# A transformer block with an NF4-quantized feed-forward part: ScalarE's decode passes, VectorE's second unit and the second norm's modulation sums placed elsewhere

## The edit

In attention ScalarE's passes begin at steps 0 and 6 of a group, not 4 and 11. VectorE's second unit of a group leaves the places between the last maxima: two of its instructions stand after all nine maxima and the third after `place_max`. One modulation tile, not three, is summed in each group; the 16 tiles of the second norm (CB and SB) are summed after the last stashed units, ahead of `x1`, and their loads, but for the first four, stand in GpSimd's queue behind the late tiles of Wo. The gate and up scalings of tile 9 move from ahead of `x1` to behind the second norm, with its whole decode. The feed-forward part begins with a stashed tile, and the division of ScalarE's passes over its steps is computed with a further bound.

```diff
@@ -99,13 +99,14 @@
 MOD_TILES = [m * KD + t for m in MOD_ORDER for t in range(KD)]
 FIRST_MODS = KD
 MOD_RING = 4
-MODS_OF_GROUP = (3,) * NKV
-MODS_BEFORE_X1 = 2 * KD + sum(MODS_OF_GROUP)
+MODS_OF_GROUP = (1,) * NKV
+MODS_BEFORE_X1 = 2 * KD + sum(MODS_OF_GROUP) + 2 * KD
 FIRST_LATE_MOD = 6
 
 
 G, U, DN = range(3)
 STASHED = 9
+FED_FIRST = 1
 DIRECT = NF - STASHED
 UNITS = 3 * NF
 STASH_UNITS = 3 * STASHED
@@ -117,9 +118,9 @@
 
 def feed_order():
 
-    order, kept, made = [], list(range(STASHED)), list(range(STASHED, NF))
-    for i in range(NF):
-        order.append(made.pop(0) if (i * DIRECT) % NF < DIRECT else kept.pop(0))
+    order, kept, made = list(range(FED_FIRST)), list(range(FED_FIRST, STASHED)), list(range(STASHED, NF))
+    for i in range(NF - FED_FIRST):
+        order.append(made.pop(0) if (i * DIRECT) % (NF - FED_FIRST) < DIRECT else kept.pop(0))
     return order
 
 
@@ -181,9 +182,9 @@
 UNIT_BUFS = 6
 LEAD = 3
 
-DECODE_AT = {1: (0, 0), 2: (0, 1), 3: (0, 2), 6: (1, 0), 7: (1, 1), 8: (1, 2)}
+DECODE_AT = {1: (0, 0), 2: (0, 1), 3: (0, 2)}
 DIVIDE_AT = 5
-LINES_AT = (4, 11)
+LINES_AT = (0, 6)
 RING, D_RING = 4, 5
 DOWN_LAG = 2
 LORA_ROWS = 2 * R
@@ -376,9 +377,17 @@
         units_of_group = (units_of_block[-1] + np.cumsum((0,) + UNITS_IN_GROUP)).tolist()
         step_of = {f: i for i, f in enumerate(FEED)}
         in_lines = [(3 * f + u, 1 if f == NF - 1 else 3, i) for f in range(STASHED + 2, NF) for i in range(LINES) for u in range(3 if f == NF - 1 else 1)]
-        lines_of_step = [-(-i * len(in_lines) // (NF - 3)) for i in range(NF - 2)] + [len(in_lines)] * 3
-        tiles_of_step = [[f for f in range(STASHED + 2, NF) if lines_of_step[i] <= max(at for at, (n, _, _) in enumerate(in_lines) if n // 3 == f) < lines_of_step[i + 1]]
-                         for i in range(NF)]
+        decoded_at = {STASHED: -1, STASHED + 1: -1}
+        lines_of_step = [0]
+        for i in range(NF):
+            at, share = lines_of_step[-1], -(-(i + 1) * len(in_lines) // (NF - 3))
+            while at < min(share, len(in_lines)) and decoded_at[in_lines[at][0] // 3 - 2] < i:
+                at += 1
+                f = in_lines[at - 1][0] // 3
+                if at == len(in_lines) or in_lines[at][0] // 3 != f:
+                    decoded_at[f] = max(i, step_of[f] - RING)
+            lines_of_step.append(at)
+        tiles_of_step = [[f for f in range(STASHED + 2, NF) if decoded_at[f] == i] for i in range(NF)]
         units_after_step = (3 * (STASHED + 2) + 3 * np.cumsum([len(t) for t in tiles_of_step])).tolist()
         assert units_of_block[-1] % 3 == 0 and units_of_group[-1] + 2 == STASH_UNITS and units_after_step[-1] == UNITS
         assert all(i < step_of[f] < i + RING + 2 for i, tiles in enumerate(tiles_of_step) for f in tiles)
@@ -599,11 +608,11 @@
                 pool.wait_ge(masked_out, MASKED_STORES * DMA * (NBLK - 1))
                 for b in range(GROUP_BUFS):
                     pool.dma_start(ks[b][QK:ROWS, :], kones_d.to_broadcast([2 * HPG, KEYS])).then_inc(kones_in, DMA)
-                load_mods(range(2 * KD + MOD_RING, MODS_BEFORE_X1))
+                load_mods(range(2 * KD + MOD_RING, mods_of_group[-1] + MOD_RING))
                 for k in range(WO_RING, KD):
                     pool.wait_ge(wo_used, k - WO_RING + 1)
                     pool.dma_start(wo[:, k - WO_RING, :], wo_d[:, k, :]).then_inc(late_wo_in[k - WO_RING], DMA)
-                load_mods(range(MODS_BEFORE_X1, len(MOD_TILES)))
+                load_mods(range(mods_of_group[-1] + MOD_RING, len(MOD_TILES)))
 
             @block.scalar
             def _(act):
@@ -1017,19 +1026,22 @@
                             decode(units[DECODE_AT[j][0]], DECODE_AT[j][1])
                         if g and j == DIVIDE_AT:
                             divide(g - 1)
+                    decode(units[1], 0)
+                    decode(units[1], 1)
                     if g + 1 < NKV:
                         place_max(g + 1)
-                        sum_mods(tiles)
-                    else:
-                        sum_mods(tiles)
-                        dve.wait_ge(mod_summed, MODS_BEFORE_X1)
+                    decode(units[1], 2)
+                    sum_mods(tiles)
+                    if g + 1 == NKV:
+                        dve.wait_ge(mod_summed, mods_of_group[-1])
                         clamp_gate(dve, chain, mod_c[:, GA, :], sign[:])
-                        chain.link(dve.tensor_scalar(mod_c[:, CB, :], mod_c[:, CB, :], 1.0, SIGNED, ALU.add, ALU.mult))
-                        dve.tensor_scalar(mod_c[:, SB, :], mod_c[:, SB, :], SIGNED, None, ALU.mult).then_inc(mod_ready, 1)
                         divide(g)
 
                 decoded(range(units_of_group[-1], STASH_UNITS))
-                decode_tile(STASHED, (G, U))
+                sum_mods(range(mods_of_group[-1], MODS_BEFORE_X1))
+                dve.wait_ge(mod_summed, MODS_BEFORE_X1)
+                chain.link(dve.tensor_scalar(mod_c[:, CB, :], mod_c[:, CB, :], 1.0, SIGNED, ALU.add, ALU.mult))
+                dve.tensor_scalar(mod_c[:, SB, :], mod_c[:, SB, :], SIGNED, None, ALU.mult).then_inc(mod_ready, 1)
                 dve.wait_ge(xres_in, DMA)
                 for j in range(KD):
                     dve.wait_ge(o_done, j // 2 + 1)
@@ -1044,7 +1056,7 @@
                 dve.wait_ge(r2_done, 1)
                 for j in range(KD):
                     dve.tensor_tensor(h2[:, j, :], h2[:, j, :], r2_ps, ALU.mult).then_inc(n2_ready, 1)
-                decode(3 * STASHED + DN, 2)
+                decode_tile(STASHED)
                 decode_tile(STASHED + 1)
 
                 for i, f in enumerate(FEED):
```

## What the kernel has to compute

```python
mod = (silu(c) @ wmod).reshape(1, 6, 1, 1024)          # sa, ca, ga, sb, cb, gb
ga, gb = (sign(g) * max(|g|, 0.25) for g in (ga, gb))
h = layernorm(x) * (1 + ca) + sa                       # x: (1, 2048, 1024)
q, k = rope(h @ Wq), rope(h @ Wk); v = h @ Wv          # 32 heads, 8 key/value heads of 32
x = x + ga * (softmax(causal(q @ k.T / sqrt(32))) @ v) @ Wo
h = layernorm(x) * (1 + cb) + sb
W = NF4[codes] * absmax                                # gate, up, down: 2752 wide, blocks of 64
y = (relu(h @ Wg + lora_g(h)) * (h @ Wu + lora_u(h)))
x = x + gb * (y @ Wd + lora_d(y))
```

## The kernel as it stood

| | before |
|---|---|
| median of 3 runs | 863.73 us (862.76 to 864.79) |
| profiled execution: its time | 864.49 us |
| its span, slowest core (core 4) | 862.7 us |
| spans of the 8 cores | 841.7 to 862.7 us |
| TensorE matmul busy | 766.7 us (89%) |
| VectorE busy | 510.2 us (59%) |
| ScalarE busy | 493.6 us (57%) |
| granted TensorE clock, dies 0 and 1 | 0.908, 0.925 of full speed |

### Its profile

The page is one execution under the profiler, slowest core; times in us unless marked ns, Lnnn a source line. Parts: engine busy times, 40 slices in busy tenths (PEclk is TensorE's granted clock), DMA queues, the critical chain, the costliest instruction groups (busy, mean ns, idle before and its releaser), DMA issues.

```text
span 862.7 us, 8200 instructions; the slowest of 8 cores (841.7 to 862.7 us)
## 1 busy us (share of the span) xinstructions
PE 766.7 (89%) x2980; PEld 511.8 (59%) x2980; DVE 510.2 (59%) x794; ACT 493.6 (57%) x440; POOL 32.4 (4%) x65
## 2 busy tenths in 40 slices
PE   1898878967369999999999999779999999999998
PEld 1485666856255335344344338647777777777775
DVE  5474777974257777777876877433744566351302
ACT  1006616564006676576656767578999998793100
POOL 0102000001000000000000001000000000000000
PEclk9999998989578999999999999869999999999999
DMA  8995989783946737548444255705427535451001
GB/s 258 297 312 160 322 247 309 217 286 84 286 89 169 202 110 220 148 143 242 147 144 146 78 191 158 233 32 198 156 71 266 194 108 173 167 147 51 25 1 49
DMA packets 59464, 147.41 MB, mean 171 GB/s; under 512 B 6712, under 2 KB 30328, under 8 KB 56456
## 3 DMA queue, kind: packets, MB, share of 16 engines
q1 hardware_dynamic: 51856, 119.56, 45.1%
q0 software_dynamic: 7568, 27.33, 10.6%
HBM read 123.54 MB, written 23.33 MB: 170 GB/s over the span
## 4 chain that ended last, share of the span: by engine, by line
PE 61%; DVE 13%; DMA 5%; ACT 3%; issue 3%; SPq 1%; DVEq 0%; ACTq 0%
PE ps L1309 18%; PE ps L1226 13%; PE ps L1326 9%; PE ps L1206 3%; PE ps L1315 3%; PE ps L1209 3%; PE ps L1179 3%; ACT decs_sb L627 2%; DVE ctx_t_sb L1000 2%; DMA qs_sb<-qh_scratch 2%; DMA xt_sb<-xt_d 2%; DMA cods_sb<-dcodes_d 2%; PE ps L1173 1%; PE ps L1322 1%; DVE rec_sb L992 1%
## 5 line engine op out<-in xcount | busy, mean ns | idle before, releaser
L627 ACT ACTIVATE decs_sb<-decs_sb,cuts_sb 128x3072 f32<-128x3072 f32 (+2 forms) x170 | 326.1, 1924 | 2.8
L1309 PE MATMUL ps<-h_sb,gu_ring_sb 128*128 128x256 f32 (+1 forms) x704 | 164.6, 388 | 0.0
L1309 PEld LDWEIGHTS ps<-h_sb,gu_ring_sb 128*128 128x128 f32 (+1 forms) x704 | 132.0, 190 | 28.2 <-issue 9.1
L707 ACT ACTIVATE pt_sb<-ps 128x512 f32<-128x512 f32 x136 | 80.9, 597 | 89.6 <-PE ps L1206 44.8
L627 ACT ACTIVATE decs_sb<-cods_sb,cuts_sb 128x3072 f32<-128x3072 int32 (+3 forms) x34 | 65.1, 1919 | 46.6 <-DMA cods_sb<-dcodes_d 46.5
L1226 PE MATMUL ps<-pt_sb,v_fix_sb 128*33 128x512 f32 x160 | 91.2, 655 | 0.0
L1326 PE MATMUL ps<-x_sb,d_ring_sb 128*128 128x256 f32 (+1 forms) x352 | 81.8, 385 | 0.0
L1098 PE MATMUL ps<-xt_sb,wkc_sb 128*128 128x256 f32 x256 | 62.2, 401 | 18.0 <-DMA xt_sb<-xt_d 9.5
L753 DVE SCALAR_TENSOR_TENSOR decs_sb<-cods_sb,decs_sb 128x1024 f32<-128x1024 f32 (+3 forms) x36 | 74.7, 2079 | 1.7
L1326 PEld LDWEIGHTS ps<-x_sb,d_ring_sb 128*128 128x128 f32 (+1 forms) x352 | 65.0, 190 | 17.4 <-issue 9.3
L1098 PEld LDWEIGHTS ps<-xt_sb,wkc_sb 128*128 128x128 f32 x256 | 50.4, 201 | 30.2 <-issue 12.8
(11 more groups left out here) (150 smaller groups left out, 815.0 us busy)
## 6 DMA issues: line engine op xcount, KB each, us to landing
wm_sb<-wmod_d POOLq DMA_DIRECT2D x40, 512.0 KB, 10.3
stash<-decs_sb SPq DMA_DIRECT2D x27, 512.0 KB, 4.0
cods_sb<-gcodes_d SPq DMA_DIRECT2D x21, 512.0 KB, 6.2
cods_sb<-ucodes_d SPq DMA_DIRECT2D x21, 512.0 KB, 5.7
cods_sb<-dcodes_d SPq DMA_DIRECT2D x21, 512.0 KB, 5.2
gu_ring_sb<-stash SPq DMA_DIRECT2D x18, 512.0 KB, 6.0
xt_sb<-xt_d SPq DMA_DIRECT2D x8, 1024.0 KB, 15.7
xtok_sb<-x_d SPq DMA_DIRECT2D x8, 1024.0 KB, 12.4
```

What stands on the lines that cost most here:

```text
L627: ins = act.activation(decs[0:rows, b:b + count, 0:cols], source[0:rows, b:b + count, 0:cols], ACT.Prelu, scale=scale, bias=cuts[0:rows, i ...
L707: act.activation(pt[at % PT_RING][:], st_ps[at % 2], ACT.Exp, scale=SCALE).then_inc(p_ready, 1)
L1309: last = pe.matmul(out, w[:, k * n:(k + 1) * n], h2[:, k, :], start=(k == 0), stop=False)
```

## Forecast, written ahead of the run

The prediction took TensorE to set the time in attention and the feed-forward steps, with late modulation loads holding the residual between them. It summed 863.7 - 1 + 19 - 4 = 878 us, range 870 to 887 us.

## Measured

Change in run time: +4.4%.

| | before | after |
|---|---|---|
| median | 864.79 us (5 runs) | 912.99 us (5 runs) |
| lowest | 862.76 us | 899.65 us |
| profiled execution: its time | 864.49 us | 899.65 us |
| its span, slowest core | 862.7 us (core 4) | 897.9 us (core 6) |
| first feed-forward matmul, slowest core | 573.4 us | 590.8 us |

The kernel is slower: the ratio to the kernel before is 1.0441 (95% interval 1.0374 to 1.0508). The ratio leaves out executions that were disturbed on one die, which the medians do not. The profiled execution was the fastest of the changed kernel; 35.2 us separate the two spans. 17.3 us of them are there when the feed-forward part begins, and 17.0 us more come between its first matmul and its last group of down matmuls (278.4 us before, 295.4 us after, on the slowest core of each, from the unrounded starts). The last 0.9 us come behind that.

A forecast was written before the change was run, and what follows sets the result against it.

The forecast's parts named there:

- Attention gives back about 1 us: In attention, taking ScalarE's passes, the second decode and modulation sums away was to make it 1 us faster, an estimate.
- The last modulation sum at about 564 us: At the output product, loads of twelve late modulation tiles were to make the residual begin about 19 us later.
- About 4 us come back: At the second norm's squares, ScalarE's passes of tile 10 were to be done well before, returning about 4 us.
- The feed-forward steps stay bound by TensorE: In the feed-forward part, TensorE was to keep setting the time, and tile 9's moved work to fit; no cost counted.
- The strongest way to the other side: At the output product, loads keep up with sums: residual at 551.5 us, only 6 us later, and 863 us in all.

## Looking back

### Why the prediction was wrong: one cost seen but sized low, the other put at nothing

The measured 4.4% are two stalls of about equal size; the prediction had the first. First, twelve modulation tiles are loaded through four slots ahead of the residual: with their sums in place but the feed-forward schedule put back the kernel took 898.3 us, with both put back 880.2 us, 18.1 us; with the sums left standing and only the loads left out it took 881.8 us, a ratio of 0.9982 to the kernel before. Second, the new feed order and the new bound together decode tiles a step or two later, so that their code buffers come free later and ScalarE, and behind it TensorE, waits for codes: with only the modulation sums put back the kernel took 893.9 us, 13.7 us above 880.2 us. The traces bear both out: in the profiled execution of the changed kernel 17.3 us of the 35.2 us are there at the first feed-forward matmul, and 17.0 us come behind it, with TensorE waiting 23.7 us for the residual and 14.1 us for the operand of down products. The two costs from the experiments add up to 31.8 us or 3.6% of 880 us (3.2% by the ratios, 1.0197 and 1.0118), under the ratio's interval of 3.7 to 5.1%. The changed kernel did not run beside them, so whether the two add up to more when they stand together is not shown.

- **Attention gives back about 1 us.** Not contradicted; 1 us is too little to be seen. TensorE still waits 1.9 us at each diagonal block, and with all but the attention part put back the kernel took 878.3 to 880.4 us where the kernel before took 878.9 to 883.2 us.
- **The last modulation sum at about 564 us, since the loads and not the sums hold it.** The mechanism was right, the size low: it started at 569.7 us and the residual at 571.4 us, 26 us late on the slowest core, not 19. Over the cores the median moved from 541.9 to 565.2 us, 23 us. The estimate took 27 us for twelve tiles and 2 MB beside them at 310 GB/s from 533 us on, and 4 us more for stash reads, in all the time of 9.6 MB. The rate was right (300 GB/s from 533 to 571 us), the bytes were not: 11.4 MB were moved there, 6.3 MB of them the twelve tiles. Six stash reads of 0.5 MB, issued from 549 us on, are 3.1 MB of the rest, 10 us at that rate and not 4; the last 2 MB are those of the estimate. Of the ring of four slots itself only one gap in the traffic shows, about 2 us at 546 to 548 us. VectorE waited 7 us for the first late tile, and the twelve late sums then start 2.3 us apart on average, over 25.8 us.
- **About 4 us come back, as ScalarE is through with tile 10 before the squares.** Right: the squares follow the centring by 0.5 us and not 4.6 us. More came back behind it, 3.3 us of it in the 32 variance matmuls (7.0 us before, behind an idle wait of 5.1 us and at a granted clock of 0.50; 3.7 us after, behind 1.0 us and at 1.00): the slowest core's first feed-forward matmul moved by 17.3 us, against the forecast of about 15 us for this part. So of the 7 us by which the term before was low all but 2 came back by what the prediction had not named; that was luck.
- **The feed-forward steps stay bound by TensorE.** This is the step that failed. Its first half, that tile 9's decode fits behind the norm, held. But the new bound had been read as a matter of bookkeeping. With the new feed order it delays the decode of tile 14 from step 5 to 6, of 16 from 8 to 9, of 17, 18 and 20 by one step each and of 19 from step 12 to 14. A tile's codes can be loaded only when the tile two before it is decoded, since there are six code buffers and a tile takes three. The first passes of tile 16 tell it. Before, with tile 14 decoded a step sooner (ScalarE's timeline):

```profile
671.82 2.85 ACT L627 ACTIVATE decs_sb<-cods_sb,cuts_sb 128x3072 f32<-128x3072 int32 x1 [1.62 <-DMA cods_sb<-dcodes_d]
```

  After:

```profile
700.44 2.85 ACT L636 ACTIVATE decs_sb<-cods_sb,cuts_sb 128x3072 f32<-128x3072 int32 x1 [11.05 <-DMA cods_sb<-dcodes_d]
```

  1.6 us of waiting have become 11.1 us. ScalarE's slack is eaten in such waits (11.1, 6.4 and 2.9 us), and at tile 20, with 13.0 us more, the ReLU of the step is late enough to stop TensorE for 11.9 us. With the bound one step looser and the new order kept, the kernel took 896.4 us and TensorE had no such wait; the order by itself does no harm there. Two cores of that kernel whose clock stood at 1.00 took 276.6 and 278.1 us for the feed-forward steps, as in the kernel before (275.2 to 278.5 us); with the tight bound and the new order two such cores took 288.4 and 291.2 us. With the bound alone, in the old order, it took 882.4 us, a ratio of 1.0024 (0.9995 to 1.0053). So neither edit stops TensorE by itself; together they do. The profile of the kernel before held the warning: ScalarE waited 46.5 us for codes in all, 12.2 us of it in the feed-forward steps, and the longest wait there, 6.3 us, stood at tile 20, where TensorE now stops.
- **The strongest way to the other side**, that loads keep up with sums, did not come; it is what leaving the loads out shows (a ratio of 0.9982).

The range of 870 to 887 us ended below the 899.7 us of the fastest execution, because a whole term of about 14 to 17 us was missing. Four other executions of the changed kernel took 910, 913, 914 and 954 us; no trace of them was taken, so what they add to 899.7 us is not shown.

### What to carry to other kernels

When work moves ahead of a serial point, price the transfers that move with it, and with them every other byte due in the same stretch. Here 11.4 MB at 300 GB/s set the time, not the 6.3 MB of the tiles alone, while the 18 us of arithmetic that moved with them were free. When a schedule table changes, print it before and after, and follow each shifted entry to the buffer it frees: one step of delay in a decode came back as 11 us of waiting for codes two tiles later. A wait that is absent from TensorE's list because another engine has slack is still a wait; see how much slack there is before a later step is called harmless.

### What the runs showed of the hardware

In the traced execution of each of the six kernels of the experiments, four to eight cores ran the feed-forward part up to about 690 us at a granted clock of 0.81, with no wait at all; in those of the kernel before and of the changed kernel no core did from 620 us on. The kernel with both parts put back shows it beside cores at full clock in one execution (core 3, then core 6; the columns are named in the first line):

```profile
core 3: us, PE busy (x) PEld busy (x) DVE busy (x) ACT busy (x) POOL busy (x), PEclk, DMA share, GB/s
...
640.00:680.00 40.00, 40.00 (x144) 29.78 (x143) 15.03 (x13) 29.97 (x13) 0.53 (x1) 0.81 0.53 185
...
700.00:800.00 100.00, 100.00 (x432) 76.94 (x431) 53.29 (x48) 79.32 (x44) 2.88 (x3) 1.00 0.45 148
```

```profile
core 6: us, PE busy (x) PEld busy (x) DVE busy (x) ACT busy (x) POOL busy (x), PEclk, DMA share, GB/s
...
640.00:680.00 40.00, 40.00 (x175) 30.77 (x173) 23.11 (x20) 39.26 (x18) 1.06 (x2) 1.00 0.66 227
...
700.00:800.00 100.00, 100.00 (x432) 76.94 (x431) 44.55 (x47) 63.07 (x44) 0.53 (x1) 1.00 0.37 121
```

In the same 40 us the one core makes 144 matmuls, the other 175. Core 3 made the feed-forward's 600 to 680 us at 0.81 and its sixteen-matmul groups in 4.49 us, not 3.72 us. What the level costs is measured in this one execution: the feed-forward part, from its first matmul to its last group of down matmuls, took 293.0 to 294.7 us on the four cores with it and 273.3 to 274.5 us on the four without, 19 us less. That is about what the kernel before took more beside the experiments (880 us) than in its own profiled time, where no core showed the level between 600 and 700 us (864 us). No trace of the kernel before was taken on the slower occasions, so the link is inferred. The Trainium skill tells of such a level in "TensorE: Matmul & The Clock Gate", section "Seeing it yourself": a limiter that takes the whole die to 13/16 of the clock. The level agrees (13/16 is 0.8125). The whole die does not: in this execution, from 640 to 680 us, cores 2, 3, 4 and 5 stood at 0.81 while 0, 1, 6 and 7 stood at 1.00, two of each die, and the measurement decides. What brings it on was not tried.
